# A node table that carries x, and node counts built from ScalarE's signs: one change to a 100,000-node graph network kernel

## The chip, the core and the metric

The kernel runs on one NeuronCore of one Trainium2 chip. The metric is device time of the launch in microseconds (us), lower is better. The kernel before was run three times outside the profiler and once under it.

## The reference, cut to what matters

Four graph layers run one after the other, each with a skip connection and a layer norm. x is 100,000 nodes by 64 floats, the graph has 50,000 edges sorted by target.

```python
deg = segment_sum(ones, dst, n)            # with self loops
dis = where(deg > 0, rsqrt(deg), 0)        # layer 0
norm_src = clip(deg_out, 1) ** -0.5        # layer 1, deg_out counts src
norm_dst = clip(deg_in, 1) ** -0.5
...
x = layernorm(x + gcn(x, src, dst, ...))   # layer 0, gathers x rows by src
x = layernorm(x + appnp(x, src, dst))      # ten steps
x = layernorm(x + message_passing(...))    # three steps
x = layernorm(x + attention(...))
```

The change touches only what comes ahead of the layers: the counts of how often each node is a source and a target, the table of per-node factors made of them, and the gather of x by source node.

## The kernel before, in words

After the preparation of weights (the span's first 54 us) two stages matter here. Each stage is a block in which the five engines run their own programs and meet at a barrier. The 50,000 edges are padded to 50 tiles of 1024; t counts pairs of tiles, u the tile in a pair, h the half of a tile.

**The count stage** (lines 285 to 566). Node number = 512 * high + low. For each of 400 columns of 128 edges and for source and target (k = 0, 1), VectorE writes two one-hot tiles, `lo` of 512 columns (line 519) and `hi` of 256 columns (line 521), into a ring of UNR = 4 buffers, and TensorE adds their product into four PSUM banks psH (line 405, two matmuls per pair). So the banks end as a 256 x 512 histogram. `count(t, u)` does 10 columns, 40 matmuls; 40 such pieces make the whole count. Between them TensorE does `flip(t, u)`: it transposes one tile of x rows gathered by target node (line 416), which GpSimd fetched with 8 indirect DMAs of 128 rows (line 378), each tile's indices having been loaded by SyncE just before (line 343). ScalarE copies the result out (line 440) and stores it with two DMAs (lines 442 and 444). A gather for tile n waits for the flip of tile n - 2. The last ten tiles are flipped after the count.

Then VectorE takes the four banks out, forms counts, prefix sums and first and last edge of each node, takes reciprocals of three square roots (line 546), and SyncE stores the table of 8 floats per node in one piece (line 361). That DMA stands behind all tile loads in SyncE's program.

**The edge stage** (lines 568 to 731). Per tile GpSimd does 8 gathers of table rows by source node (line 596) and then 8 gathers of x rows by source node (line 601). VectorE copies the table's part away (line 701), scales the x rows (line 706), TensorE transposes (line 668), VectorE scans sums (line 714), and SyncE stores three tiles of results.

```python
with pool.Fori(0, NS // 2) as t:
    for u in range(2):
        hold(pool, (S["nidx"][u], ...), (S["copied"], ...), (S["flipped"], freed2(t, u, 1)))
        for q in range(2 * QJ): ...    # T <- node_table, 8 gathers
        for q in range(2 * QJ): ...    # GX <- x, 8 gathers
```

All later stages are left as they are.

Of the kernel before, what the change touches and what calls it, by code (L numbers as in the profile page):

```python
# [19 lines left out]
N_NODES = 100000  # L20
# [16 lines left out]
PAD_NODE = HI * LO - 1  # L37
CREDIT = 4
# [6 lines left out]
def build(nc, x, src, dst, edge_attr, W1, b1, W2, b2, msg_w, msg_b, upd_w, upd_b,  # L45
# [18 lines left out]
    src_get = dram("src_get", [EP], i32)  # L64
    dst_get = dram("dst_get", [EP], i32)
    node_table = dram("node_table", [2 * P * LO, 8])
# [28 lines left out]
    idx_out = sb("idx_out", [P, NQ], i32)  # L95
    a_src = sb("a_src", [P, NQ])
# [70 lines left out]
    with ctx:  # L167

        with ExitStack() as s:
# [17 lines left out]
            with nc.Block() as block:  # L187
# [34 lines left out]
                def _(sp):  # L222
# [26 lines left out]
                    load(src_get[0:N_EDGES].rearrange("(a b) -> a b", a=16), src.rearrange("(a b) -> a b", a=16))  # L249
                    load(src_get[N_EDGES:EP].rearrange("(a b) -> a b", a=16), padz[:])  # L250
# [7 lines left out]
                    for k in range(2):  # L258
                        load(tab[k][EP:EP + P, :], zeros[:, 0:D])
                    sp.wait_ge(loaded, 16 * nw[0])  # L260
# [22 lines left out]
        UNR = 4  # L283
# [4 lines left out]
        with stage(["onehot", "counted", "flipped", "flip_read", "chain"],  # L288
                   ["idx", "got", "attr"], ["kept", "attr_kept"]) as (block, S, sbt, pst):
# [3 lines left out]
            lo, hi = sbt("lo", [P, 2, NQ]), sbt("hi", [P, 2, NQ])  # L293
            ramp_i, ramp = sbt("ramp_i", [P, LO], i32), sbt("ramp", [P, LO], f16)
            oh = sbt("oh", [P, UNR, 2, LO + 2 * P], f16)
            I = sbt("I", [P, 2, 2 * QJ], i32)
# [18 lines left out]
            ntab = sbt("ntab", [P, 2 * LO, 8])  # L315
            nothing = sbt("nothing", [P, HALF], f16)

            with ExitStack() as s2:
# [12 lines left out]
                rows_ok = s2.enter_context(nc.semaphore("rows_ok"))  # L331

                @block.sync
                def _(sp):
                    for k in range(3):
                        sp.dma_start(dsts[:, k, :], dst_pad[k:k + EP].rearrange("(r c) -> r c", r=NS)).then_inc(once, 16)
# [3 lines left out]
                    def loads(t):  # L340
                        for u in range(2):
                            hold(sp, (S["flipped"], freed2(t, u, 1)))
                            sp.dma_start(I[:, u, :].rearrange("p (h j) -> p h j", j=QJ),
                                         edge_view(dst_get, t, u)).then_inc(S["idx"][u], 16)
                            av = edge_view(attr_pad.rearrange("e d -> (e d)"), t, u, EDGE_DIM)
                            for h in range(2):
                                sp.dma_start(G[:, u, h * QJ:(h + 1) * QJ, D:AW],
                                             av[:, h, :].rearrange("p (j d) -> p j d", d=EDGE_DIM)
                                             ).then_inc(S["attr"][u], 16)
# [5 lines left out]
                    with sp.Fori(1, NS // 2) as t:  # L355
                        loads(t)
# [4 lines left out]
                    sp.dma_start(node_table.rearrange("(b p l) f -> p b (l f)", b=2, p=P),  # L361
                                 ntab[:].rearrange("p (b l) f -> p b (l f)", b=2)).then_inc(stored, 16)
# [3 lines left out]
                    sp.wait_ge(stored, 80)  # L366

                @block.gpsimd
                def _(pool):
# [3 lines left out]
                    with pool.Fori(0, NS // 2) as t:  # L373
                        for u in range(2):

                            hold(pool, (S["idx"][u], t * 16 + 16), (S["flipped"], freed2(t, u, 1)))
                            for q in range(2 * QJ):
                                nc.gpsimd.indirect_dma_start(  # L378
                                    out=G[:, u, q, 0:D], out_offset=None, in_=x[:, :],
                                    in_offset=bass.IndirectOffsetOnAxis(ap=I[:, u, q:q + 1], axis=0),  # L380
# [3 lines left out]
                def _(pe):  # L384
# [35 lines left out]
                    with pe.Fori(0, HT) as t:  # L420
                        for u in range(2):
                            count(t, u)
                            flip(t, u)
                    pe.wait_ge(sums_ok, 1)
# [9 lines left out]
                def _(act):  # L434
                    def out_of_bank(t):
                        for u in range(2):
# [1452 lines left out]
```

## Time and profile before

| what | value |
|---|---|
| median of three runs | 11466.68 us (11456.09 to 11469.9) |
| the profiled execution's own time | 11462.3 us |
| its span | 11460.5 us |
| mean granted TensorE clock | 0.727 |
| GpSimd busy in the span | 7846.2 us, 68% |
| TensorE (matmul) busy | 6998.6 us, 61% |
| VectorE busy | 6231.5 us, 54% |
| ScalarE busy | 3958.0 us, 35% |

The shares are averages over stages that have different limits, so they do not say what one stage is worth. The span is the profile's time axis, which starts at its first instruction. A row of the timeline gives start, duration, engine, line, what is written and read, and in square brackets the idle time ahead of it with what ended it. A row of a group gives busy time and mean duration of one instruction, then the idle time ahead of the group's instructions.

### The profile page before, as it was taken

The page shows a single profiled execution, that of the slowest core. Times are in us where ns is not written, and L with a number is a line of the kernel's source. Part 1 is how long each engine was busy: PE and PEld are TensorE (multiplying, and loading weights), DVE is VectorE, ACT ScalarE, POOL GpSimd, SP SyncE. Part 2 cuts the span into 40 slices and gives each one's busy share as a digit, 9 for nine tenths or more (in the row PEclk, how much of TensorE's full clock was granted, in tenths as well). Part 3 has the DMA queues.
Part 4 walks back from the last instruction along what each step waited for, and adds up shares of the span by engine and source line. Part 5 has one row for each costly group of instructions (what it writes and reads, how often), then busy time and mean ns, then how long its engine had stood idle before and what let it go on. Part 6 is the DMA issues. An engine that isn't in the chain of part 4 may idle for free. (4 is left out here: it accounts for less than half of the span.)

```text
span 11460.5 us, 163524 instructions
## 1 busy us (share of the span) xinstructions
PE 6998.6 (61%) x25019; PEld 4150.5 (36%) x25019; DVE 6231.5 (54%) x9660; ACT 3958.0 (35%) x7639; POOL 7846.2 (68%) x7615
## 2 busy tenths in 40 slices
PE   6711114456676767676767666653778888776444
PEld 3311112234344545454545444432343434332222
DVE  7811128878744444444444444444775444556777
ACT  1100012245533333333333333321454434565554
POOL 5767768766576767676767667676666767554555
PEclk9955556667766766676767677655788999998666
DMA  3333347778722222222222222234786767675222
GB/s 62 59 69 61 63 75 217 217 211 233 204 77 71 77 70 77 70 77 70 77 71 77 70 73 75 73 96 110 212 213 200 222 201 225 207 229 163 100 98 74
DMA packets 1054018, 1411.16 MB, mean 123 GB/s; under 512 B 430669, under 2 KB 677819, under 8 KB 1053560
## 3 DMA queue, kind: packets, MB, share of 16 engines
q1 hardware_dynamic: 636280, 950.37, 28.2%
q0 software_dynamic: 243264, 233.94, 11.0%
q10 hardware_dynamic: 174400, 226.15, 5.9%
q14 instruction: 62, 0.51, 0.0%
q8 instruction: 12, 0.20, 0.0%
HBM read 879.18 MB, written 536.54 MB: 124 GB/s over the span
## 5 line engine op out<-in xcount | busy, mean ns | idle before, releaser
L832 POOL DMA_INDIRECT G<-tab,I x3600 | 3458.0, 961 | 1365.4 <-issue 1073.8
L865 DVE TENSOR_TENSOR_SCAN ST<-K,ST,psT 64x512 f32<-64x512 bf16 x900 | 1143.4, 1270 | 566.5 <-PE psT L914 511.0
L914 PE MATMUL psT<-ident,M 128*64 128x128 f32 x3600 | 777.7, 374 | 855.6 <-issue 768.5
L1218 POOL DMA_INDIRECT G<-tab,idx_src_gl x800 | 972.7, 1216 | 374.2 <-issue 249.3
L1618 POOL DMA_INDIRECT G<-tab,idx_src_gf x800 | 786.3, 983 | 459.9 <-issue 246.1
L914 PEld LDWEIGHTS psT<-ident,M 128*64 128x64 f32 x3600 | 513.9, 151 | 1093.5 <-issue 1002.3
L1228 POOL DMA_INDIRECT out_y<-SR,IO x400 | 550.9, 1377 | 410.8 <-issue 363.1
L847 DVE TENSOR_TENSOR M<-G,a_src 128x256 f32<-128x256 f32 x900 | 358.4, 425 | 844.1 <-DMA G<-tab,I 829.1
L1806 DVE TENSOR_TENSOR_SCAN ST<-KW,ST,psG 64x512 f32<-64x512 bf16 (+1 forms) x300 | 384.7, 1282 | 626.9 <-ACT psG L1731 575.3
L921 PE MATMUL psB<-ident,ST 64*128 64x64 f32 x3600 | 638.1, 310 | 56.6 <-issue 56.6
L921 PEld LDWEIGHTS psB<-ident,ST 64*128 64x128 f32 x3600 | 499.0, 210 | 436.8 <-issue 436.8
L1218 POOL DMA_INDIRECT G<-tab,idx_src_gf x400 | 472.3, 1181 | 247.8 <-PE psT L1254 127.1
L1001 ACT COPY SR<-psB 128x256 f32<-128x256 f32 x900 | 312.2, 372 | 794.1 <-PE psB L921 772.9
L668 PE MATMUL psF<-ident,GX 128*128 128x128 f32 x400 | 97.0, 424 | 775.3 <-DVE GX L706 415.0
L378 POOL DMA_INDIRECT G<-in_x,I x400 | 433.2, 1083 | 143.5 <-issue 130.3
L1618 POOL DMA_INDIRECT G<-tab,idx_src_gl x400 | 404.4, 1011 | 167.4 <-issue 130.5
L881 DVE SCALAR_TENSOR_TENSOR Yr<-psC,Sr 128x250 f32<-128x250 f32 x200 | 83.8, 419 | 725.1 <-ACT Sr L995 725.1
L1254 PE MATMUL psT<-ident,G 128*128 128x128 f32 x1200 | 258.7, 398 | 339.6 <-issue 239.4
L596 POOL DMA_INDIRECT T<-node_table,I x400 | 380.2, 950 | 124.5 <-issue 121.0
L601 POOL DMA_INDIRECT GX<-in_x,I x400 | 377.7, 944 | 121.9 <-issue 121.9
L995 ACT ACTIVATE Hr<-psC,bias 128x250 f32<-128x250 f32 x200 | 94.0, 470 | 994.1 <-PE psC L937 994.1
L937 PE MATMUL psW<-Qr,avg 128*128 128x250 f32 x800 | 280.2, 433 | 252.7 <-ACT Qr L995 252.0
(262 smaller groups left out, 17022.6 us busy)
## 6 DMA issues: line engine op xcount, KB each, us to landing
tab<-SR ACTq DMA_DIRECT2D x550, 256.0 KB
X<-state_X SPq DMA_DIRECT2D x200, 512.0 KB, 6.6
TOT<-totT SPq DMA_DIRECT2D x300, 256.0 KB, 5.3
state_X<-XO SPq DMA_DIRECT2D x150, 512.0 KB
K<-maskF SPq DMA_DIRECT2D x450, 128.0 KB
G<-tab,I POOLq DMA_INDIRECT x3600
tab<-SR SPq DMA_DIRECT2D x200, 256.0 KB
XS<-state_X SPq DMA_DIRECT2D x100, 512.0 KB
```

The source lines that it names most:

```text
L378: nc.gpsimd.indirect_dma_start(out=G[:, u, q, 0:D], out_offset=None, in_=x[:, :], in_offset=bass.IndirectOffsetOnAxis(ap=I[:, u, q:q + 1], ...
L596: nc.gpsimd.indirect_dma_start(out=T[:, u, q, :], out_offset=None, in_=node_table[:, :], in_offset=bass.IndirectOffsetOnAxis(ap=I[:, u, 0, ...
L601: nc.gpsimd.indirect_dma_start(out=GX[:, u, q, 0:D], out_offset=None, in_=x[:, :], in_offset=bass.IndirectOffsetOnAxis(ap=I[:, u, 1, q:q + ...
L832: nc.gpsimd.indirect_dma_start(out=G[:, u, q, :], out_offset=None, in_=tin[:, :], in_offset=bass.IndirectOffsetOnAxis(ap=I[:, u, q:q + 1], ...
L847: nc.vector.tensor_tensor(M[:, q, :], G[:, u, q, :], a_src[:, bass.DynSlice(q0 + h * QJ, QJ)].unsqueeze(2).to_broadcast([P, QJ, D]), ALU.m ...
L865: nc.vector.tensor_tensor_scan(out=ST[:, u, h * HALF:(h + 1) * HALF], data0=K[:, u, h * HALF:(h + 1) * HALF], data1=psT[h][0:D, :], initia ...
L914: last = nc.tensor.transpose(psT[h][0:D, :].rearrange("f (p j) -> f j p", j=QJ)[:, j, :], M[:, h * QJ + j, :], ident[:])
L921: last = nc.tensor.transpose(psB[h][:, j * D:(j + 1) * D], ST[:, u, h * HALF:(h + 1) * HALF].rearrange("f (p j) -> f j p", j=QJ)[:, j, :], ...
L1218: nc.gpsimd.indirect_dma_start(out=G[:, u, q, D:P], out_offset=None, in_=tab[tab_in][:, :], in_offset=bass.IndirectOffsetOnAxis(ap=idx_all ...
L1228: nc.gpsimd.indirect_dma_start(out=out[:, :], out_offset=bass.IndirectOffsetOnAxis(ap=IO[:, u, q:q + 1], axis=0), in_=SR[:, u, q, :], in_o ...
L1618: nc.gpsimd.indirect_dma_start(out=G[:, s, j, h, :], out_offset=None, in_=tab[tab_in][:, :], in_offset=bass.IndirectOffsetOnAxis(ap=idx_al ...
L1806: nc.vector.tensor_tensor_scan(out=along(ST[wide, s, cols(h)]), data0=along(KW[wide, s, cols(h)]), data1=along(psG[h][wide, :]), initial=c ...
```

## The change

What it does:

- The node table becomes rows of NF + D = 72 floats: 8 factors and the node's x row. ScalarE copies x into it inside the count loop, in 40 DRAM-to-DRAM DMAs of 2500 rows. The edge stage gathers one row per edge instead of two: 8 indirect DMAs per tile instead of 16. The 8 factors are stored in six pieces behind the loads of the last six tiles, in rows of 32 bytes that lie 288 bytes apart; four pieces have 128 partitions and two have 68.
- The high one-hot becomes a step: for one tile in four VectorE writes 2 * (ramp > high), for three in four ScalarE writes sign(ramp - high - 0.5). TensorE then takes differences of neighbouring rows of the sums with two small matrices, step_up and step_on, in six f32 matmuls. The ring has 5 buffers.
- Index tiles stay in SBUF for the whole stage (idx_dst, idx_src, loaded once), and GpSimd's two loops are written out.
- The table's square roots go straight into the table, and the reciprocals are taken after the gather, on the edge stage's rows.

The diff, cut:

```diff
-    node_table = dram("node_table", [2 * P * LO, 8])
+    node_table = dram("node_table", [HI * LO, NF + D])
...
-        UNR = 4
+        UNR = 5
...
+            def by_scalar(c, k):
+                return k == 1 or c % 2 == 1
...
+                    sp.dma_start(idx_dst[:].rearrange("p (s j) -> p s j", j=QJ), listing(dst_get)).then_inc(listed, 16)
...
+                    early = HT + 2
+                    pieces = [(0, part) for part in range(4)] + [(1, part) for part in range(2)]
-                    with sp.Fori(1, NS // 2) as t:
+                    with sp.Fori(1, early) as t:
                         loads(t)
...
                     sp.wait_ge(table_ok, 1)
-                    sp.dma_start(node_table.rearrange("(b p l) f -> p b (l f)", b=2, p=P),
-                                 ntab[:].rearrange("p (b l) f -> p b (l f)", b=2)).then_inc(stored, 16)
+                    sp.wait_ge(roots, 1)
+                    for i, (b, part) in enumerate(pieces):
+                        loads_of(early + i // 2, i % 2)
+                        parts, width = min(P, HI - b * P), LO // (4 if b == 0 else 2)
+                        some = slice(part * width, (part + 1) * width)
+                        sp.dma_start(node_table[b * P * LO:(b * P + parts) * LO, 0:NF]
+                                     .rearrange("(p l) f -> p l f", l=LO)[:, some, :],
+                                     ntab[0:parts, b * LO:(b + 1) * LO, :][:, some, :]).then_inc(stored, 16)
...
-                                hold(pe, (S["onehot"], t * (4 * HC) + (c * 2 + k + 1) + CREDIT))
+                                hold(pe, (S["onehot"], t * (4 * HC) + (c * 2 + k + 1) + CREDIT),
+                                     *([(S["stepped"], t * (3 * HC) + steps_by(c, k) + CREDIT)] if by_scalar(c, k) else []))
...
+                    pe.wait_ge(steps_out, 4)
+                    for k in range(2):
+                        for b in range(2):
+                            last = nc.tensor.matmul(psH[k][b][:], step_up[:], sq[:, k, b * LO:(b + 1) * LO],
+                                                    start=True, stop=(b == 1))
+                            if b == 0:
+                                last = nc.tensor.matmul(psH[k][b][:], step_on[:], sq[:, k, LO:2 * LO], start=False, stop=True)
...
+                    def steps(t, u):
+                        for i in range(HC):
+                            c = u * HC + i
+                            for k in range(2):
+                                if by_scalar(c, k):
+                                    hold(act, (S["counted"], t * (4 * HC) + (2 * c + k + 1)))
+                                    nc.scalar.activation(oh[:, c % UNR, k, LO:LO + 2 * P], ramp[:, 0:2 * P], ACT.Sign,
+                                                         bias=less[:, k, bass.DynSlice(t * (2 * HC) + c, 1)]
+                                                         ).then_inc(S["stepped"], 1)
...
-                    def out_of_bank(t):
+                    def out_of_bank(t, copying):
                         for u in range(2):
+                            if copying:
+                                steps(t, u)
                             for h in range(2):
...
+                            if copying:
+                                some = bass.DynSlice(t * (2 * XR) + u * XR, XR)
+                                act.dma_start(node_table[some, NF:NF + D], x[some, :]).then_inc(S["xcopied"][u], 16)
...
                             for q in range(2 * QJ):
                                 nc.gpsimd.indirect_dma_start(
-                                    out=T[:, u, q, :], out_offset=None, in_=node_table[:, :],
-                                    in_offset=bass.IndirectOffsetOnAxis(ap=I[:, u, 0, q:q + 1], axis=0),
+                                    out=GX[:, u, q, 0:NF + D], out_offset=None, in_=node_table[:, :],
+                                    in_offset=bass.IndirectOffsetOnAxis(ap=idx_src[:, c + q:c + q + 1], axis=0),
                                 ).then_inc(S["got"][u], 16)
-                            for q in range(2 * QJ):
-                                nc.gpsimd.indirect_dma_start(
-                                    out=GX[:, u, q, 0:D], out_offset=None, in_=x[:, :],
-                                    in_offset=bass.IndirectOffsetOnAxis(ap=I[:, u, 1, q:q + 1], axis=0),
-                                ).then_inc(S["gotx"][u], 16)
```

How the programs of two engines move. First ScalarE in the count loop, one tile of it, as it stands before. XT is the SBUF copy of the transposed tile, psX its PSUM bank.

```order
L440 COPY XT<-psX_0 80x512
L114 ISA
L440 COPY XT<-psX_0 80x512
L442 ISA
L442 DMA state_X<-XT 64x1024
L444 ISA
L444 DMA attrT<-XT 16x1024
```

The same place now: the last of a tile's 15 sign instructions, the tile's copies and DMAs, and the first sign of the next tile.

```order
L498 ACTIVATE oh<-ramp,less 128x256
...
L509 COPY XT<-psX_0 80x512
L511 ISA
L511 DMA state_X<-XT 64x1024
L513 ISA
L513 DMA attrT<-XT 16x1024
L517 ISA
L517 DMA node_table<-in_x 2500x64
L115 ISA
L498 ISA
L498 ACTIVATE oh<-ramp,less 128x256
```

All 15 signs of a tile stand ahead of its two copies, and the next tile's first sign stands behind its third DMA.

Second, SyncE at the end of the count stage. Before, after the loop over all tile loads:

```order
L358 DMA maskF<-msk 50x1024
L359 DMA maskR<-msk 50x1024
L361 DMA node_table<-ntab 128x2x4096
L364 DMA row_dis_d<-degs 50x1024
L365 DMA row_ndst_d<-degs 50x1024
```

Now, with the loads of the last tiles (G from attr_pad, line 369):

```order
L385 DMA maskR<-msk 50x1024
L369 DMA G<-attr_pad 128x4x16 x2
L392 DMA node_table<-ntab 128x128x8
...
L392 DMA node_table<-ntab 68x256x8
L369 DMA G<-attr_pad 128x4x16 x2
L392 DMA node_table<-ntab 68x256x8
L396 DMA row_dis_d<-degs 50x1024
```

The table's store is now six DMAs, each between the loads of two tiles, and the last two have 68 partitions and 256 rows in each.

## Rows read from the trace of the kernel before

**Rows 1.** The page, part 1: busy time of the engines.

```profile
PE 6998.6 (61%) x25019; PEld 4150.5 (36%) x25019; DVE 6231.5 (54%) x9660; ACT 3958.0 (35%) x7639; POOL 7846.2 (68%) x7615
```

**Rows 2.** Windows of count loop and edge stage: length, busy per engine, clock, DMA share, GB/s.

```profile
84.00:530.00 446.00, 397.79 (x1914) 190.78 (x1915) 384.69 (x1601) 67.23 (x98) 339.10 (x311) 0.98 0.29 58
900.00:1100.00 200.00, 33.63 (x160) 26.75 (x160) 35.83 (x50) 19.03 (x40) 151.55 (x160) 0.50 0.32 62
```

**Rows 3.** Groups by line in the edge stage, 900 to 1100 us: GpSimd.

```profile
L596 POOL DMA_INDIRECT T<-node_table,I x80 | 76.4, 956 | 24.4 <-issue 24.4
L601 POOL DMA_INDIRECT GX<-in_x,I x80 | 75.6, 945 | 24.4 <-issue 24.4
```

**Rows 4.** Timeline of an edge tile: its last gather and its last scan.

```profile
1018.95 0.94 POOL L601 DMA_INDIRECT GX<-in_x,I  x1 [0.30 <-issue]
...
1024.75 1.28 DVE L714 TENSOR_TENSOR_SCAN ST<-KF,ST,psF 64x512 f32<-64x512 bf16 x1 [0.30 <-DVE ST L714]
```

**Rows 5.** Groups by line in the count loop, 85 to 530 us.

```profile
L405 PE MATMUL psH<-oh 128*128 128x512 f16 x1600 | 360.2, 385 | 10.0 <-DVE oh L521 9.6
L378 POOL DMA_INDIRECT G<-in_x,I x310 | 339.3, 1095 | 106.9 <-issue 94.0 <-DMA I<-dst_get 9.5 <-PE psX L416 3.3
L519 DVE TENSOR_SCALAR oh<-ramp,lo 128x512 f16<-128x512 f16 x798 | 283.6, 355 | 59.7 <-PE psH L405 58.5 <-issue 0.2
L521 DVE TENSOR_SCALAR oh<-ramp,hi 128x256 f16<-128x256 f16 x798 | 224.0, 281 | 0.0
```

**Rows 6.** Timeline of one count tile: TensorE's flip and next count, ScalarE behind it.

```profile
305.52 1.04 PE L416 MATMUL psX<-ident,G 128*80 128x128 f32 x8 [1.21 <-issue]
306.21 1.07 ACT L440 COPY XT<-psX 80x512 f32<-80x512 f32 x2 [8.53 <-PE psX L416]
306.62 8.79 PE L405 MATMUL psH<-oh 128*128 128x512 f16 x40
307.51 0.50 ACTq L442 DMA_DIRECT2D state_X<-XT  x1
308.17 0.69 ACTq L444 DMA_DIRECT2D attrT<-XT  x1
```

**Rows 7.** A pause of TensorE in the count loop, and the windows behind it.

```profile
136.90 1.85 PE L416 MATMUL psX<-ident,G 128*80 128x128 f32 x8 [2.08 <-issue]
...
136.00:138.00 2.00, 1.10 (x6) 1.03 (x7) 0.39 (x2) 0.04 (x1) 1.70 (x2) 0.74 0.11 32
138.00:140.00 2.00, 2.00 (x8) 1.04 (x7) 0.17 (x1) 1.99 (x3) 1.39 (x3) 0.50 0.06 17
140.00:142.00 2.00, 2.00 (x10) 0.84 (x8) 1.72 (x7) 0.33 (x1) 1.70 (x2) 0.91 0.53 70
```

**Rows 8.** Groups of later stages: an ACTIVATE of 250 columns, f32 matmuls of 512.

```profile
L995 ACT ACTIVATE Hr<-psC,bias 128x250 f32<-128x250 f32 x200 | 94.0, 470 | 994.1 <-PE psC L937 994.1
...
L1245 PE MATMUL psM<-Y,W1b 128*128 128x512 f32 x56 | 33.6, 747 | 0.3 <-issue 0.3
```

**Rows 9.** SyncE's issue of 25,600 pieces of 16 bytes, and DMA from 62 to 70 us.

```profile
62.37 8.23 SPq L353 DMA_DIRECT2D de<-dst_pad  x2
...
q1 hardware_dynamic: 12386, 0.25, 91.9%
```

**Rows 10.** DMA queue of the gathers, 200 to 400 us: packets, MB, share of 16 engines.

```profile
q0 software_dynamic: 4588, 4.70, 11.1%
```

**Rows 11.** DMA share in 40 slices of 5013 to 5017 us (0.1 us each).

```profile
DMA  0000000760322324366799999745949157680001
```

**Rows 12.** DMA from SyncE, 1673 to 1677 us: row stores of 16-byte pieces.

```profile
q1 hardware_dynamic: 1886, 0.34, 47.4%
```

**Rows 13.** Timeline at the count stage's end: last flip of the loop, last gather, next stage.

```profile
529.83 1.04 PE L416 MATMUL psX<-ident,G 128*80 128x128 f32 x8 [1.14 <-issue]
...
632.92 0.94 POOL L378 DMA_INDIRECT G<-in_x,I  x1 [0.30 <-issue]
...
653.25 1.70 SPq L139 DMA_DIRECT2D primer<-ident  x6
```

More of the change, by code:

```diff
@@ L37 @@
 PAD_NODE = HI * LO - 1
+NF = 8
 CREDIT = 4
@@ L259, in _ @@
                         load(tab[k][EP:EP + P, :], zeros[:, 0:D])
+                    rest = HI * LO - N_NODES
+                    load(node_table[N_NODES:HI * LO, NF:NF + D].rearrange("(p a) d -> p a d", p=rest // 4),
+                         zeros[0:rest // 4, 0:4 * D].rearrange("p (a d) -> p a d", d=D))
                     sp.wait_ge(loaded, 16 * nw[0])
@@ L287, in build @@
         AW = D + EDGE_DIM
-        with stage(["onehot", "counted", "flipped", "flip_read", "chain"],
-                   ["idx", "got", "attr"], ["kept", "attr_kept"]) as (block, S, sbt, pst):
+        with stage(["onehot", "stepped", "counted", "flipped", "flip_read", "chain"],
+                   ["got", "attr"], ["kept", "attr_kept", "xcopied"]) as (block, S, sbt, pst):
             step = S["chain"]
@@ L341, in loads, with loads_of @@
                         for u in range(2):
[L342 to L349, printed above, removed]
+                            loads_of(t, u)
+                    def loads_of(t, u):
+                        hold(sp, (S["flipped"], freed2(t, u, 1)))
+                        av = edge_view(attr_pad.rearrange("e d -> (e d)"), t, u, EDGE_DIM)
+                        for h in range(2):
+                            sp.dma_start(G[:, u, h * QJ:(h + 1) * QJ, D:AW],
+                                         av[:, h, :].rearrange("p (j d) -> p j d", d=EDGE_DIM)
+                                         ).then_inc(S["attr"][u], 16)
                     loads(0)
@@ L372, in _ @@
                     nc.gpsimd.iota(ei[:], pattern=[[1, SUP]], base=0, channel_multiplier=SUP).then_inc(ramp_ok, 1)
-                    with pool.Fori(0, NS // 2) as t:
+                    nc.gpsimd.memset(step_up[:], 0.0)
+                    nc.gpsimd.memset(step_on[:], 0.0).then_inc(drawn, 1)
+                    pool.wait_ge(drawn, 1)
+                    nc.gpsimd.affine_select(out=step_up[:], in_=step_up[:], compare_op=ALU.not_equal, fill=-0.5,
+                                            base=0, pattern=[[1, P]], channel_multiplier=-1)
+                    nc.gpsimd.affine_select(out=step_on[:], in_=step_on[:], compare_op=ALU.not_equal, fill=0.5,
+                                            base=1 - P, pattern=[[1, P]], channel_multiplier=-1).then_inc(drawn, 1)
+                    pool.wait_ge(drawn, 2)
+                    nc.gpsimd.affine_select(out=step_up[:], in_=step_up[:], compare_op=ALU.not_equal, fill=0.5,
+                                            base=1, pattern=[[1, P]], channel_multiplier=-1).then_inc(drawn, 1)
+                    pool.wait_ge(listed, 16)
+                    for t in range(NS // 2):
                         for u in range(2):
-                            hold(pool, (S["idx"][u], t * 16 + 16), (S["flipped"], freed2(t, u, 1)))
+                            c = (2 * t + u) * (2 * QJ)
+                            hold(pool, (S["flipped"], freed2(t, u, 1)))
                             for q in range(2 * QJ):
@@ L544, in _ @@
                     link(l)
-                    for k in range(3):
-                        nc.vector.reciprocal(ntab[:, :, k], sq[:, k, :])
                     link(nc.vector.tensor_tensor(first_e[:], incl[:], cnt[:, 1, :], ALU.subtract))
```

113 lines of the change are left out of this document (67 added, 46 removed).

## The prediction

> **What bounds the kernel now.** The page first: GpSimd is busiest, 7846 us or 68% [rows 1], and that is an average, so the windows of the two changed stages come next. In the edge stage (900 to 1100 us, ten tiles of 20 us) GpSimd is busy 151.5 of 200 us and every other engine under 36 [rows 2]. Its groups show 160 gathers at 956 and 945 ns, each with about 0.305 us of idle time ahead that is ended by its own issue [rows 3]: GpSimd never waits for anybody, and a gather costs 1.25 us whether it fetches 32 or 256 bytes a row. This stage is GpSimd's alone.
>
> The count loop (84 to 530 us, 40 tiles, 11.15 us each) is different: TensorE 398, VectorE 385 and GpSimd 339 us of 446 are all near the edge, at a clock of 0.98 [rows 2]. GpSimd's gathers there cost 1.095 us and again 0.30 ahead [rows 5], so 8 of them fill 11.2 us: they set the pace, with VectorE (20 pairs at 0.355 + 0.281, overlapping) and TensorE (8.79 us of counting and 1.04 of flipping per tile [rows 6]) less than 2 us behind. ScalarE does 67 us of work in it and waits the rest.
>
> **The edge stage: -500 us.** 400 of 800 gathers go, 400 x 1.25 = 500 us [rows 3]. What stays must keep up with a tile in 10 us instead of 20. TensorE, VectorE and ScalarE need 3.4, 3.6 and 1.9 us per tile [rows 2], and the new reciprocal is small. The chain of one tile, from the end of its last gather at 1019.9 to the end of its last scan at 1026.0, is 6.1 us [rows 4], under 10, and buffers are two deep. DMA at a share of 0.32 goes to some 0.6 [rows 2]. So GpSimd stays the bound. Nothing hides it and nothing is behind it, so the 500 us reach the end.
>
> **The count loop: ScalarE comes between two tiles, +166 us.** The signs relieve VectorE, but they stand in ScalarE's program ahead of the tile's copies, the copies wait for the flip, and the flip stands on TensorE behind the last count of the same tile. So the first sign of tile n + 1 cannot start before ScalarE has copied out and stored tile n. Today's tile gives the times after the flip's end at 306.56 [rows 6]: copies until 307.28, first store issued by 308.01, second by 308.86, that is 2.3 us. Then comes the new DMA of 2500 rows. Its issue is not in the trace; bounds are 0.5 us (a store here) and 8.23 us for 25,600 pieces, of which 2500 are 0.8, on top of a store's 0.5: 1.3 [rows 9]. I take 1.1, as many pieces cost more than few. With 0.35 of gaps and a sign of 0.47 (an ACTIVATE of 250 columns [rows 8]) the sign is there 4.2 us after the flip. TensorE meanwhile can do one pair (0.44 us), so it stands 3.8 us in each tile. After that 15 signs of some 0.45 (6.8 us) stay ahead of 8.8 us of counting.
>
> A pause also costs clock. After a pause of 2.08 us the granted clock fell from 1.00 to 0.74 and 0.50 (1.2 GHz) and was back at 0.91 and rising four us later, with TensorE fully busy meanwhile [rows 7]; some 3.3 us at half rate lose 1.65 us of work. Longer pauses in each tile should do this each time. So a tile takes 8.8 + 1.04 + 3.8 + 1.65 = 15.3 us against 11.15, times 40 is +166 us. Bounds: the pause 3.2 to 4.2, the clock's part 0 to 1.65, gives 13.0 to 15.7 us a tile, +75 to +180. The relief of VectorE, and of the gathers that it slows (1.095 against 0.95), is worth nothing at this pace.
>
> The copy of x itself is hidden. A gather packet of 1 KB, four rows, takes 0.111 x 200 x 16 / 4588 = 77 ns of an engine [rows 10], 19 ns a row; 2500 rows on 16 engines are 3.0 us a tile. But a transfer whose row count is no multiple of 16 does not use all of them: the store of 125 rows in the appnp stage shows as a share of 0.2 to 0.4 (3 to 6 engines, mostly 2 to 3 tenths) for a microsecond, just before a 128-row store shows 0.9 [rows 11]. On four engines the copy is 625 x 19 = 12 us a tile, and with 0.29 x 11.15 = 3.2 us of other traffic just fits into 15.3. The Trainium skill (DMA: Bandwidth & Descriptors, on why a DMA increments its semaphore by 16) says that the largest number up to 16 that divides both sides' slowest dimension is taken, which for 125 is 5, as seen; for 2500 it is 10, and the copy would be 250 x 19 = 4.8 us, well hidden, so the sum would not move.
>
> **The loop's start: +6 us.** The new index load of 12,800 pieces stands first on SyncE (4.1 us of issue, and by 12,386 packets in 0.92 x 8 us some 7.6 us of transfer [rows 9]), and the data that VectorE waits for stand behind it. I take 6.
>
> **The stage's tail: +65 us.** Before, the loop's last flip is at T = 530.9, the last gather ends at 633.9, the next stage's first DMA is at 653.25, T + 122.4 [rows 13]. Now ScalarE's copies of the sums start at about T + 3.6, the six f32 matmuls are 12 instructions of 0.75 us [rows 8], 9 us, then VectorE's sums: the eight remaining gather groups start near T + 26 and last 80 us, T + 106 as before. The table's pieces start at about T + 40, one per tile. A small packet in SyncE's row stores costs at most 0.474 x 4 x 16 / 1886 = 16 ns, the share of larger packets included [rows 12]; the small loads give 0.919 x 8 x 16 / 12386 = 9.5 ns [rows 9]. I take 12. The first four pieces, 16,384 packets on 16 engines, take 12 us each and roughly keep the tile's pace of 10. The last two have 17,408 packets from 68 partitions, again no multiple of 16. By [rows 11] I give them four engines: 4352 x 12 = 52 us each. The fifth starts at T + 80, holds up the last tile's load behind it, and the sixth ends at T + 184; with 3 us to the barrier it is T + 187, +65. Bounds: all 16 engines, +0; 16 ns on four, +100. The Trainium skill's rule (same page and section) also gives 4 for 68, by its division.
>
> **Sum**: -500 + 166 + 6 + 65 = -263 us on the profiled execution's 11462.3, so 11199; the median lies 4.4 higher. I say **11200 us**. A measurement of this kernel tells 0.2% (23 us) from no change.
>
> **Rivals.**
>
> *ScalarE does not come between.* If TensorE's pause stays under 2 us as today (0.5 to 2.6 us of wait is already hidden in 11.15), the loop keeps 11 us and nothing is lost: -500 + 6 + 65 = -429, 11035; with the pieces on all engines -494, 10970. Against it: the order of the programs leaves no other work. For it: only my estimate of the new issue. Chance 0.13.
>
> *The table's small writes are dear.* This ends on the other side. The rows show 16-byte writes that lie side by side; these are 32 bytes, 288 apart. At the price of a 1 KB gather packet, 77 ns, or even 44 ns, the pieces, which one queue carries one after the other, no longer follow the tiles: per busy engine 4 x 1024 + 2 x 4352 = 12,800 packets from T + 40. At 44 ns that is 563 us, end T + 606, 419 us above my forecast: 11620. It eats the whole gain from 32 ns a packet on ((184 + 263 - 40) / 12.8). For it: nothing in the trace writes so scattered. Against it: 9.5 to 16 ns for every small packet seen. The Trainium skill (DMA: Bandwidth & Descriptors, Specifications) holds that below 512 B the engines read, modify and write, which speaks for a price above a load's. Chance 0.06; at 20 to 30 ns (11260 to 11430) another 0.09.
>
> *The edge stage does not halve.* Something else takes over there, most likely DMA at twice the rate (share over 0.9) or SyncE's stores; at 13 us a tile instead of 10 it gives 150 back: 11350. Against it: no row is over 0.6 when doubled. Chance 0.06.
>
> *The forecast* has 0.66.
>
> **The numbers.** The range reaches from the first rival's better half to the dear writes' lower half: 10970 to 11340. Faster by over 0.2%: 0.93; within 0.2%: 0.01; slower: 0.06.
>
> **What would show it.** Right: 400 gathers at 1.25 us in the edge stage, which lasts some 515 us; a tile of the count loop at about 15 us with TensorE idle over 3 us behind each flip, released by ScalarE's sign; a clock well below 0.98 there; the last two pieces as a low DMA share for 100 us before the barrier. Wrong: a loop at 11 us; signs issued during the copies; gathers in the edge stage waiting for flips; a count stage that ends within 130 us of its loop; or one that takes over 300.

## The result, and the profile after

The changed kernel takes **11254.5 us** in the median of four runs (11236.41 to 11265.68), against 11467.5 for the kernel before beside it: ratio 0.9821, 95% interval 0.9809 to 0.9833. It is faster by 213 us. The forecast was 11200, range 10970 to 11340.

The profiled execution took 11265.7 us, 197 less than the one of before. Where these went is read by cutting both spans at the same four points: the first count matmul, the end of the count loop's last flip, and the primer stores that open the next two stages.

| stretch | before | after | change | forecast |
|---|---|---|---|---|
| start to first count | 84.8 | 92.0 | +7.2 | +6 |
| count loop, 40 tiles | 446.1 | 634.2 | +188.0 | +166 |
| tail of the count stage | 122.4 | 217.5 | +95.1 | +65 |
| edge stage | 1025.5 | 547.5 | -478.0 | -500 |
| all later stages | 9781.7 | 9772.8 | -9 | 0 |

**The count loop.** Windows of the kernel after; the columns are those of [rows 2]. The first covers the whole loop, the second the same 446 us as in [rows 2], the third lies in the edge stage, the last four follow one tile in steps of 2 us.

```profile
92.00:726.00 634.00, 473.12 (x1920) 208.74 (x1920) 315.67 (x999) 298.32 (x678) 302.07 (x313) 0.83 0.43 80
84.00:530.00 446.00, 326.51 (x1318) 143.67 (x1319) 227.16 (x708) 208.37 (x474) 213.97 (x220) 0.84 0.45 79
1100.00:1300.00 200.00, 64.20 (x304) 50.85 (x304) 70.19 (x114) 36.15 (x76) 147.83 (x155) 0.50 0.57 121
138.00:140.00 2.00, 0.33 (x2) 0.00 (x0) 0.35 (x1) 0.61 (x2) 1.05 (x1) 1.00 0.17 16
140.00:142.00 2.00, 0.00 (x0) 0.00 (x0) 0.00 (x0) 0.57 (x2) 1.66 (x2) 0.93 0.95 197
142.00:144.00 2.00, 1.92 (x5) 0.73 (x6) 0.35 (x1) 2.00 (x6) 1.39 (x3) 0.50 0.69 146
144.00:146.00 2.00, 2.00 (x8) 0.80 (x7) 1.28 (x4) 1.88 (x5) 1.67 (x2) 0.72 0.90 146
```

In the 446 us in which TensorE finished the loop before (1914 matmuls recorded) it now does 1318, with the first 8 us of that window still ahead of the loop. It is idle for 161 of the 634 us, and its busy time is 473 us for work that took 398 before. The last four windows show why both happen. It stands from 138.3 to 142.1, and then works at a clock of 0.50 (1.2 GHz) and 0.72. The timeline of that tile gives the chain:

```profile
136.87 1.04 PE L461 MATMUL psX<-ident,G 128*80 128x128 f32 x8
137.55 1.07 ACT L509 COPY XT<-psX 80x512 f32<-80x512 f32 x2 [4.14 <-PE psX L461]
137.74 0.59 PE L450 MATMUL psH<-oh 128*128 128x512 f16 x2
138.84 0.55 ACTq L511 DMA_DIRECT2D state_X<-XT  x1
139.58 0.45 ACTq L513 DMA_DIRECT2D attrT<-XT  x1
140.28 0.84 ACTq L517 DMA_DIRECT2D node_table<-in_x  x1
141.43 5.15 ACT L498 ACTIVATE oh<-ramp,less 128x256 f16<-128x256 f16 x12 [2.82 <-issue]
142.08 9.85 PE L450 MATMUL psH<-oh 128*128 128x512 f16 x38 [3.75 <-ACT oh L498]
```

This is [rows 6] with three new things. TensorE has a pair's worth of work (2 matmuls, 0.59 us) behind the flip, then it waits 3.75 us for ScalarE's first sign. That sign stands behind two copies and three DMA issues. And the 38 matmuls behind it take 9.85 us. There are 39 such waits, from 3.75 to 4.7 us, most of them 3.84 or 4.39. What follows them differs more than they do. Three tiles with the same wait:

```profile
173.37 11.25 PE L450 MATMUL psH<-oh 128*128 128x512 f16 x38 [3.84 <-ACT oh L498]
206.78 9.93 PE L450 MATMUL psH<-oh 128*128 128x512 f16 x38 [3.84 <-ACT oh L498]
269.92 8.36 PE L450 MATMUL psH<-oh 128*128 128x512 f16 x38 [3.84 <-ACT oh L498]
```

Around the last one the granted clock stays at 1.00 in every window of 2 us from 264 to 278. From 172 to 180 us, around the first one, it is 0.61, 0.50, 0.50 and 0.69. So the same wait can cost no clock at all or almost 3 us of it. The groups of the loop say the same once for all tiles: the idle time of the count matmuls is ended by ScalarE's signs, and one matmul takes 443 ns against 385 in [rows 5].

```profile
L450 PE MATMUL psH<-oh 128*128 128x512 f16 x1600 | 444.7, 443 | 170.5 <-ACT oh L498 160.9 <-DVE oh L600 9.6
L422 POOL DMA_INDIRECT G<-in_x,idx_dst x313 | 302.1, 965 | 327.8 <-PE psX L461 240.6 <-issue 87.2
```

A gather is down from 1095 to 965 ns, since VectorE writes fewer tiles, and GpSimd now waits for flips.

**The tail.** SyncE's timeline; a duration is the issue, including its own queue's wait. The last flip ends at T = 726.2.

```profile
767.32 0.63 SPq L392 DMA_DIRECT2D node_table<-ntab  x1
780.87 1.22 SPq L369 DMA_DIRECT2D G<-attr_pad  x2
782.13 0.63 SPq L392 DMA_DIRECT2D node_table<-ntab  x1
...
825.97 0.54 SPq L392 DMA_DIRECT2D node_table<-ntab  x1
826.61 60.58 SPq L369 DMA_DIRECT2D G<-attr_pad  x2
887.24 0.52 SPq L392 DMA_DIRECT2D node_table<-ntab  x1
887.80 50.80 SPq L396 DMA_DIRECT2D row_dis_d<-degs  x1
...
943.62 1.71 SPq L140 DMA_DIRECT2D primer<-ident  x6
```

The first four pieces are issued 14.7 us apart. The fifth, the first with 68 partitions, holds the load behind it for 60.6 us, and the sixth holds the row store for 50.8. SyncE's DMA queue from 850 to 885 us, all of it inside the fifth piece's transfer (packets, MB, share of 16 engines):

```profile
q1 hardware_dynamic: 11901, 0.38, 47.6%
```

The same queue from 766 to 794 us, with pieces of 128 partitions:

```profile
q1 hardware_dynamic: 30841, 1.05, 104.9%
```

And from 769.4 to 781.8 us, the first of these pieces alone:

```profile
q1 hardware_dynamic: 16400, 0.52, 130.8%
```

The first of the three is 340 packets per us, by which 17,408 packets last 51.2 us. The last is a piece of 128 partitions: its 16,384 packets go in 12.3 us, and those of the three behind it in 13.0 to 13.9. Between two pieces, while the loads go, 1 to 3 us pass without a packet of either. The share adds up the times of all packets. Values above 100% show that packets overlap on an engine, so a share is not a number of engines.

**The edge stage.** The window 1100 to 1300 has the same pattern as [rows 2] at twice the work: GpSimd is busy 148 of 200 us, everything else under 71, DMA share 0.57. The group of the 400 gathers:

```profile
L674 POOL DMA_INDIRECT GX<-node_table,idx_src x400 | 381.3, 953 | 137.7 <-issue 135.3
```

The timeline at one of three places where their gap is not 0.30 us:

```profile
1094.36 0.94 POOL L674 DMA_INDIRECT GX<-node_table,idx_src  x1 [5.64 <-issue]
1095.61 0.95 POOL L674 DMA_INDIRECT GX<-node_table,idx_src  x1 [0.30 <-issue]
```

The gathers last 518.4 us, 1.296 each, not 1.25. The pauses of 5.64, 5.55 and 5.21 us stand ahead of gathers 113, 225 and 337, counted from 0.

### The profile page after: what moved, and what is told of

Its sections match the earlier page's. It is cut to its first block and busy times, and to the rows that moved or that the text cites. A ratio compares the mean times of both kernels' runs of the same rounds, so it can differ in the third digit from the quotient of the medians.

```text
span 11263.9 us, 163746 instructions
## 1 busy us (share of the span) xinstructions
PE 7079.5 (63%) x25031; PEld 4171.4 (37%) x25031; DVE 6158.7 (55%) x9110; ACT 4192.8 (37%) x8221; POOL 7426.3 (66%) x7220
## 5 line engine op out<-in xcount | busy, mean ns | idle before, releaser
L422 POOL DMA_INDIRECT G<-in_x,idx_dst x400 | 394.0, 985 | 379.9 <-PE psX L461 259.9
L450 PE MATMUL psH<-oh 128*128 128x512 f16 x1600 | 444.7, 443 | 170.5 <-ACT oh L498 160.9
L674 POOL DMA_INDIRECT GX<-node_table,idx_src x400 | 381.3, 953 | 137.7 <-issue 135.3
L600 DVE TENSOR_SCALAR oh<-ramp,lo 128x512 f16<-128x512 f16 x800 | 289.2, 365 | 315.0 <-PE psH L450 293.6
```

Source lines behind the costliest of these rows:

```text
L422: nc.gpsimd.indirect_dma_start(out=G[:, u, q, 0:D], out_offset=None, in_=x[:, :], in_offset=bass.IndirectOffsetOnAxis(ap=idx_dst[:, c + q: ...
L450: last = nc.tensor.matmul(psH[k][b][:], oh[:, c % UNR, k, LO + b * P:LO + (b + 1) * P], oh[:, c % UNR, k, 0:LO], start=False, stop=True, s ...
L674: nc.gpsimd.indirect_dma_start(out=GX[:, u, q, 0:NF + D], out_offset=None, in_=node_table[:, :], in_offset=bass.IndirectOffsetOnAxis(ap=id ...
```

## The experiments

All stand against the kernel before, run beside them on the same chip (its medians were 11452 to 11467 us). "After" is the changed kernel, 11254.5. Stretches come from each experiment's own trace, cut as above.

### 1. The next tile's first signs ahead of the copies

```diff
-                    def steps(t, u):
-                        for i in range(HC):
+                    def steps(t, u, chunks):
+                        for i in chunks:
...
                             if copying:
-                                steps(t, u)
+                                steps(t, u, range(UNR, HC))
+                                if not (last and u == 1):
+                                    steps(t, u + 1, range(UNR))
...
+                    steps(0, 0, range(UNR))
-                    with act.Fori(0, HT) as t:
+                    with act.Fori(0, HT - 1) as t:
                         out_of_bank(t, True)
+                    out_of_bank(HT - 1, True, True)
```

> ScalarE writes the first five chunks' signs of tile n + 1 ahead of tile n's copies out of the bank; nothing else changes. Theory (the count loop's cost is the wait behind each flip for ScalarE's first sign, and the clock that falls after it): TensorE's pause of 4.1 us per tile goes to under 1 us, the granted clock in the loop goes from 0.83 to 0.95 or more, a tile takes 11.0 to 11.6 us instead of 15.86, and the program ends 170 to 195 us earlier, 11060 to 11085 us. First rival (ScalarE is the limit, or signs and copies compete): a tile stays above 13 us and the program above 11150. Second rival (the clock is low for another reason, such as the differences' smaller operands): the pause goes, but a count still takes over 10 us; a tile takes some 12.5 us, 11120.

Measured: **11042.7 us** (11021.3 to 11049.5), ratio 0.9637 (0.9620 to 0.9653), 212 below after. The loop takes 409.2 us, 10.23 a tile. The loop's window:

```profile
92.00:501.00 409.00, 389.89 (x1917) 188.16 (x1918) 318.08 (x1001) 281.56 (x677) 299.36 (x310) 1.00 0.69 124
```

Its two leading groups:

```profile
L450 PE MATMUL psH<-oh 128*128 128x512 f16 x1600 | 359.9, 381 | 23.2 <-DVE oh L604 12.4 <-ACT oh L498 10.8
L422 POOL DMA_INDIRECT G<-in_x,idx_dst x310 | 300.2, 968 | 109.7 <-issue 96.2 <-PE psX L461 13.5
```

The wait for signs went from 160.9 to 10.8 us, the clock from 0.83 to 1.00, and the matmul from 443 to 381 ns. Both rivals fall. The expectation was too careful: it set a tile back to the 11 to 11.6 us of before, but the loop is now 37 us shorter than before's. The gather of 968 ns and a gap of 0.30, eight times, is 10.1 us: the gathers set the pace again, each shorter than before's 1095 ns, with TensorE busy 95% beside them.

### 2. The copy of x issued by SyncE

```diff
-                    def loads(t):
+                    def loads(t, copying=False):
                         for u in range(2):
                             loads_of(t, u)
+                            if copying:
+                                some = bass.DynSlice(t * (2 * XR) + u * XR, XR)
+                                sp.dma_start(node_table[some, NF:NF + D], x[some, :]).then_inc(S["xcopied"][u], 16)
...
-                            if copying:
-                                some = bass.DynSlice(t * (2 * XR) + u * XR, XR)
-                                act.dma_start(node_table[some, NF:NF + D], x[some, :]).then_inc(S["xcopied"][u], 16)
```

> The copy of x into the node table is issued by SyncE, behind the tile's loads, instead of by ScalarE behind the tile's stores; the signs stay where they are. Theory (the copy costs what its issue of 0.84 us adds to ScalarE's chain between two tiles, and nothing through the DMA engines): TensorE's pause goes from 4.1 to some 3.2 us, the tile from 15.86 to some 15.0 us, the program ends 25 to 40 us earlier, 11215 to 11230. Rival (the issue lies beside something else that ends as late, such as the loads of the next tile): the pause stays at 4.1 us and the time at 11255. Second rival (the copy competes with the loads when it is issued ahead of the next tile's): the flips wait for G and the time rises.

Measured: **11172.8 us** (11158.7 to 11197.6), ratio 0.9750 (0.9737 to 0.9764), 82 below after, twice what was expected. The loop takes 558.4 us, 75.8 less; its window:

```profile
92.00:650.00 558.00, 449.17 (x1919) 203.69 (x1919) 318.30 (x999) 295.11 (x677) 302.57 (x313) 0.88 0.53 90
```

The group of its count matmuls:

```profile
L459 PE MATMUL psH<-oh 128*128 128x512 f16 x1600 | 421.0, 426 | 118.4 <-ACT oh L507 108.8 <-DVE oh L605 9.6
```

The wait for signs fell by 52 us (160.9 to 108.8), 1.3 a tile. The issue is 0.84 us of that, and the gap beside it 0.25 to 0.3. TensorE's busy time fell by another 24 us, with a clock of 0.88 instead of 0.83. The mechanism was the theory's; what it missed is the gap of an issue and the clock's part. The copy's traffic is still there, and no wait for it shows. How long one copy takes is in the trace of after, 142 to 146 us, where ScalarE's queue carries only its rows:

```profile
q10 hardware_dynamic: 1964, 0.50, 69.0%
```

That is 491 rows per us, 5.1 us for 2500, a third of a tile's time. The prediction had weighed 12 us and 4.8 us, and the second is near.

### 3. Pieces of 64 and 4 partitions

```diff
-                    pieces = [(0, part) for part in range(4)] + [(1, part) for part in range(2)]
+                    pieces = [(0, P, part, 4) for part in range(4)] + [(P, 64, part, 2) for part in range(2)]
...
+                    store_piece(P + 64, HI - P - 64, 0, 1)
                     for i, piece in enumerate(pieces):
```

> The table's two pieces of 68 partitions are cut into two pieces of 64 partitions and one of 4 partitions, which is issued ahead of all others. Theory (a transfer with 68 rows outermost uses few of the 16 engines): each of the two last pieces takes some 14 us instead of 51, the piece of 4 partitions some 5 to 8 us (2048 packets on 4 engines), and the program ends 50 to 70 us earlier, 11185 to 11205 us. Rival (the last pieces are slow since they write two times wider pieces, or since the loads of G share their queue): they still take about 50 us each, and the time stays at 11255 or goes up by the extra piece.

Measured: **11177.2 us** (11166.1 to 11182.6), ratio 0.9749 (0.9732 to 0.9765), 77 below after. The tail takes 143.9 us, 73.6 less. SyncE's timeline, fifth and sixth of the large pieces:

```profile
826.30 0.68 SPq L386 DMA_DIRECT2D node_table<-ntab  x1
827.07 21.00 SPq L369 DMA_DIRECT2D G<-attr_pad  x2
848.12 0.64 SPq L386 DMA_DIRECT2D node_table<-ntab  x1
848.81 11.81 SPq L401 DMA_DIRECT2D row_dis_d<-degs  x1
...
865.35 1.71 SPq L140 DMA_DIRECT2D primer<-ident  x6
```

A piece of the same width with four partitions fewer holds the row store for 11.8 us instead of 50.8. So the number of partitions was it, not the width, and not the loads in the same queue. The gain is above the expected 50 to 70 us, although the piece of 4 partitions took 10.0 us from its first packet to its last instead of 5 to 8. The queue from 850 to 853 us, inside the last piece, with no other queue at work:

```profile
q1 hardware_dynamic: 5101, 0.16, 76.4%
```

That is 1700 packets per us, five times the 340 of a piece of 68 partitions alone. Over its whole 12.3 us, partly beside ScalarE's stores, the last piece moves 1330 per us, 3.9 times as many. The rule of the Trainium skill (DMA: Bandwidth & Descriptors, on why a DMA increments its semaphore by 16) gives 4 engines for 68 and 16 for 64. The trace agrees that 68 partitions work at a fraction of the rate, less than a third of it and down to a fifth, by what runs beside the pieces of 64 and 128. How many engines worked is not in it.

### 4. VectorE writes all high parts

```diff
             def by_scalar(c, k):
-                return k == 1 or c % 2 == 1
+                return False
```

> VectorE writes all high parts' tiles of the count loop again; the sums, their differences at the end, the merged table and the copy of x stay. So this is the merged table without ScalarE's signs. Theory (the signs cost the loop its 188 us, and the copy of x nothing): a tile takes 11.1 to 11.6 us, TensorE's pause is back at 0.5 to 2.6 us, and the program ends 170 to 190 us earlier than with the signs, 11065 to 11085. Rival (the copy of x, its issue on ScalarE or its share of the DMA engines, is what stretches a tile): a tile stays at 13 us or more and the program above 11140.

Measured: **11073.0 us** (11068.3 to 11078.2), ratio 0.9663 (0.9646 to 0.9679), 181 below after. The loop takes 455.1 us, 11.38 a tile; TensorE's idle time is 9.8 us in the group that had 170.5. The copy of x is still in ScalarE's program, where nobody waits for it now. Its gathers:

```profile
L422 POOL DMA_INDIRECT G<-in_x,idx_dst x310 | 340.5, 1098 | 114.5 <-issue 99.2 <-PE psX L461 15.4
```

The rival falls. So the change without its signs is worth 386 us, and the signs as they stand in it take 181 of these back. Runs 2 and 4 don't add up: the issue of the copy costs 82 us only as long as signs stand behind it, and this is part of the 181. Against run 1 the signs are worth having: with them in the right place the loop is 46 us shorter than here and the program 30 us faster. The gather of 968 instead of 1098 ns is 1.04 us a tile, 42 of the 46 us.

### 5. A warm TensorE

```diff
                             count(t, u)
                             flip(t, u)
+                            for _ in range(16):
+                                nc.tensor.matmul(psD[:], nothing[:, 0:P], nothing[:], start=True, stop=True)
```

> Sixteen matmuls of zeros into an unused bank stand on TensorE behind each flip, in the place where it would pause for ScalarE's first sign. Theory (part of the loop's cost is the clock that falls after each pause): the granted clock in the loop goes to 0.98 or more, the 38 matmuls of a count after the pause take 8.4 us instead of 10.5, a tile takes 13.6 to 14.2 us instead of 15.86, the program ends 65 to 90 us earlier, 11165 to 11190. Rival (the count is slow since it follows ScalarE's signs one by one, and the clock is only seen low beside it): the count still takes 10 us or more, and the time stays within 20 us of 11255.

Measured: **11179.3 us** (11175.1 to 11189.0), ratio 0.9756 (0.9739 to 0.9772), 75 below after. The loop takes 549.1 us, 13.73 a tile. Its window:

```profile
92.00:641.00 549.00, 522.85 (x2543) 248.80 (x2544) 310.58 (x1000) 285.29 (x679) 302.51 (x314) 1.00 0.50 93
```

The groups of the count and of the warming matmuls:

```profile
L450 PE MATMUL psH<-oh 128*128 128x512 f16 x1600 | 359.9, 380 | 35.6 <-ACT oh L500 25.9 <-DVE oh L602 9.6
L470 PE MATMUL psD<-nothing 128*128 128x512 f16 x624 | 141.0, 379 | 0.0
```

The chain through ScalarE is untouched, TensorE only has something to do in it, and the count's matmuls go from 444.7 to 359.9 us: 84.8 us, 2.1 a tile, are the clock. That is 45% of the loop's loss. The rival falls: ScalarE writes its signs one by one as before, and the count is fast.

### 6. The gathers in a loop, and two edits combined

```diff
-                    for t in range(NS // 2):
+                    with pool.Fori(0, NS // 2) as t:
...
-                                    in_offset=bass.IndirectOffsetOnAxis(ap=idx_src[:, c + q:c + q + 1], axis=0),
+                                    in_offset=bass.IndirectOffsetOnAxis(ap=I[:, u, q:q + 1], axis=0),
...
+                            sp.dma_start(I[:, u, :], idx_src[:, bass.DynSlice((2 * t + u) * 2 * QJ, 2 * QJ)]
+                                         ).then_inc(S["nidx"][u], 16)
```

> The edge stage's 400 gathers are issued from a loop on GpSimd instead of from written-out code; their indices come into a small tile by a load per tile of work on SyncE. Theory (the three pauses of some 5.5 us at gathers 113, 225 and 337 belong to written-out code, since the looped gathers of the kernel before have none): no pause over 1 us, the stage 15 to 17 us shorter, the program 11236 to 11242. Rival (the pauses belong to GpSimd's queue, whatever the form of the code, or the loop's own cost per tile takes their place): the pauses stay, or the gap between gathers grows from 0.30 us, and the time stays at 11255 or above.

Measured: **11252.8 us** (11247.7 to 11262.4), ratio 0.9825 (0.9812 to 0.9839): no difference from after, and 11 us above the expected range. The gathers take 533.1 us against 518.4. The three pauses are smaller (2.26 us ahead of gathers 113, 225 and 337, with 1.56 ahead of 112), but up to 2.8 us stand ahead of many others whose number divides by 16. The timeline at the first of them:

```profile
1078.23 0.94 POOL L675 DMA_INDIRECT GX<-node_table,I  x1 [1.56 <-issue]
1081.43 0.94 POOL L675 DMA_INDIRECT GX<-node_table,I  x1 [2.26 <-issue]
```

The theory that written-out code alone makes the pauses falls; with it they are longer.

With runs 1 and 3 in the same kernel as well:

> Three of the edits together: the signs of the next tile ahead of the copies, the table's pieces of 68 partitions cut into 64 and 4, the edge stage's gathers in a loop. Theory (the three costs add, as they lie in different stretches of one program): 11255 - 212 - 77 - 16 is 10950, range 10940 to 10965. Rival (the gathers and loads behind the loop set the end of the count stage once its loop is short and its pieces quick, so that part of the pieces' gain is lost): the stage's tail is over 155 us instead of 144, and the time 10965 to 11030.

Measured: **10975.0 us** (10973.0 to 10989.2), ratio 0.9585 (0.9572 to 0.9598), 10 above the expected range. The tail is 142.6 us and the loop 414.8, so the rival falls too: the shortfall is the edge stage with 566.3 us. To separate it, the same kernel without the loop:

> Two edits together: the signs of the next tile ahead of the copies, and the table's pieces of 68 partitions cut into 64 and 4; the edge stage's gathers stay written out. Theory (the loop around the gathers costs what it saves and more, 1.333 against 1.296 us a gather over 400 gathers, 15 us): the program takes 10955 to 10965 us, 10 to 20 less than with the loop as well (10975). Rival (the loop was neutral, and the 25 us that the three edits together fell short of their sum are lost in the count stage): 10970 to 10980, the same as with the loop.

Measured: **10962.9 us** (10957.0 to 10969.6), ratio 0.9571 (0.9558 to 0.9584). It is the fastest of all, 292 below after and 496 below before. Runs 1 and 3 alone gave 212 and 77, together 289: the two costs add. With the loop the median is 12 us higher, but the two intervals of the ratio overlap, so the times alone don't show it. The traces do: the edge stage takes 566.3 us with the loop and 548.7 without, and count loop and tail differ by 6 us together.

Last, the loop with two passes in its body:

```diff
+                    with pool.Fori(0, NS // 4) as t:
+                        gathers(2 * t)
+                        gathers(2 * t + 1)
+                    gathers(NS // 2 - 1)
```

> As the looped gather, but with two passes of the loop written out in its body, so that a pass issues 32 gathers, as many as a pass of the kernel before, whose loop has no pause at all over 800 gathers. Theory (what the loop costs, up to 2.8 us at the start of a pass, goes with the number of passes): 12 starts instead of 24, the gathers of the stage take 522 to 527 us instead of 533. Rival A (the length of the body decides, as the next pass is fetched during it): no pause but those near 113, 225 and 337, 505 to 512 us. Rival B (the pauses at starts belong to the waits for the index load, not to the branch): pauses at every sixteenth gather again, 533 us.

Measured: **11262.8 us** (11257.8 to 11279.7), ratio 0.9836 (0.9820 to 0.9853), no difference from after. The gathers take 527.9 us. Pauses of 0.7 to 3 us stand ahead of gathers 80, 112, 144, 160, 208, 272, 336 and others, so inside a pass as well as at its start, and 2.3 us again ahead of 113, 225 and 337. The one ahead of 160, at the start of a pass, and the one ahead of 144, in the middle of one:

```profile
1158.02 0.94 POOL L675 DMA_INDIRECT GX<-node_table,I  x1 [2.97 <-issue]
1135.37 0.94 POOL L675 DMA_INDIRECT GX<-node_table,I  x1 [1.20 <-issue]
```

That speaks for rival B, a wait of each pair of tiles for its index load, by where the pauses stand, though the total is the theory's but for 1 us. SyncE's times in the trace of the first loop fit it: the load for gather 48, which pauses, is issued at 988.4, 5.7 us ahead of it, and the load for gather 56, which doesn't pause, at 995.5, 8.5 us ahead. Against it, gather 128 has its load only 4.7 us ahead and doesn't pause, and the only long wait that the profile puts down to the load is the first gather's, 2.40 us. So B is likely and not shown; it was not tested by taking that load away.

## Why the prediction held, and where it was off

**The bounds** were read rightly. GpSimd alone sets the edge stage before and after, and the 400 gathers left in it never wait for a buffer beyond the usual gap of 0.30 us.

**The edge stage, -500.** It gave -478. The gathers' part is -483: three pauses that no row of before shows make a gather 1.296 us instead of 1.25. The rest is 7 us more behind the last gather and 2 less ahead of the first.

**The count loop, +166.** It was +188, outside the prediction's own bounds of 75 to 180 for this stage. The mechanism is shown three times over. Take the copies from between, and the wait goes (run 1). Take one DMA issue from between, and it shrinks (run 2). Leave ScalarE out, and it is not there (run 4). The forecast's two terms were each a little small: TensorE's idle time is 4.02 us a tile (160.9 / 40), not 3.8, and its work 11.83 us (473.1 / 40), not 8.8 + 1.04 + 1.65 = 11.49. The two make the missing 22 us. The term mis-sized most is the clock's. It was taken as 1.65 us from the single pause in [rows 7], with 1.65 also as its upper bound, and it measures 2.1 in the mean (run 5). One pause could not give it: behind waits of 3.84 us the 38 matmuls took anything from 8.36 to 11.3 us, so the clock's part of one tile lies between 0 and 2.9 us. The rival "ScalarE does not come between" has fallen; the estimate of the new issue, 1.1 us, was 0.84 with a gap of 0.25.

That the relief of VectorE is worth nothing was right at this pace, and only at this pace: in run 1 it is worth 1.15 us a tile.

**The start, +6.** It was +7.2, by the load that the prediction named: VectorE's first mask operation starts 7.2 us later, at the end of a wait of 2.7 us for its data. The change also has VectorE clear ntab just ahead of it, 6.9 us, which that wait covers.

**The tail, +65.** It was +95. The first piece starts at T + 41, 40 being said. The first four then took 58.6 us where 40 had been allowed, the tiles' pace of 10 us each. This is the step that was mis-sized. The prediction's own 12 us each would have given 48, and the other 10 us are transfers of up to 13.9 us and the gaps between them. The fifth took 61.3 us from its issue to that of the sixth, 52 being said. 4.6 us pass there without a packet of a piece, and its transfer takes 56.5 us, with the last gathers of the stage running beside its start. The sixth took 51.3, and the next stage began 4 us behind its last packet instead of 3. Run 3 shows that only the 68 made the 51 us. The way to the four engines does not hold, though: it read the share in [rows 11] as a number of engines, and by that reading the 0.476 of a piece of 68 partitions would be 7.6. What the runs show is 340 packets per us; that 12 ns and four engines give the same is in part luck.

**The dear small writes** have fallen: a packet of 32 bytes takes 12.0 to 13.6 ns on 16 engines beside gathers (12.3 to 13.9 us for 16,384 packets), 9.4 ns with nothing beside it (16 x 3 us / 5101, run 3), and 11.8 (51.2 us / 4352) if the 68 partitions use four. The Trainium skill's statement (DMA: Bandwidth & Descriptors, Specifications) that writes under 512 B are read, modified and written back had been weighed as a price above a load's 9.5 ns. No such price shows in run 3's 9.4 ns, and the price of a gather packet, 44 to 77 ns, is not seen anywhere. The lower end that the prediction gave this rival, 11260 at 20 ns, does not follow from its own sum, which gives 11312; 11260 belongs to 16 ns.

**The x copy** was hidden as said, but only its traffic. Its issue on ScalarE was on the path, which the sum contained as 1.1 us a tile, 44 us; run 2 puts the whole of it at 76 us of the loop, with the clock.

## What to carry to other kernels

When an engine with spare time takes over work for another, look at what stands ahead of that work in its own program. Here 15 cheap instructions on an engine that was 15% busy cost 181 us, and the same instructions, half of them moved ahead of the copies, gained 30. Count the DMA issues between. Count a pause of TensorE about one and a half times, as it often comes back at half clock: here 4.0 us of waiting brought 2.1 us of lost clock in the mean of 40 tiles, and anything from 0 to 2.9 in one. And look at the outermost size of each DMA: a piece of 68 partitions took 51 to 57 us, one of 64 with the same row width 12 to 14.

## What was not expected of the hardware

- GpSimd's indirect DMAs pause for 4.6 to 6.0 us ahead of gathers 113, 225 and 337 of the edge stage when the code is written out (after and the six experiments that leave it so), and for 2.26 to 2.36 us when they are looped (three runs), always 112 apart. The looped edge stage of the kernel before has no gap above 0.5 us behind its first in 800 gathers. But its next stage, whose gathers (line 1218) are written out, has such pauses at the same three counts, of 3.2 to 4.1 us: the first is the row below. So the price stood in the trace of before, one stage further on, and the prediction did not look there. It is 16 us here, and what makes the pause is open: the rows gathered there have 256 bytes, as x had in the looped stage without pauses, so their size is not it, and the form of the code changes its length but not its place.

```profile
1871.10 0.94 POOL L1218 DMA_INDIRECT G<-tab,idx_src_gl  x1 [4.13 <-issue]
```

- An indirect gather takes 1095 to 1098 ns while VectorE writes 20 high tiles per tile of work, and 965 to 968 ns while it writes 5, in the same loop with the same data. Run 4 changes nothing but who writes these tiles, so GpSimd's pace hung on VectorE's load. The prediction knew of it (1.095 against 0.95) and rightly gave it no worth as long as TensorE waits for signs; run 1 is where it pays.
- Executions with the same count loop differed in it by up to 20 us (634.2 in after, 613.8 in the looped gather, 629.1 in run 3), at clocks of 0.83, 0.86 and 0.84 over it with nearly the same waits for signs (160.9, 159.4 and 160.8 us). A gain of 20 us in this kernel cannot be read from one trace's loop as long as it has pauses.
